# Heads 4 to 7 of the decay exponents moved between the halves of a relation product, and all decay weighing moved ahead of the relation rows

### What is the reference?

```python
x = x + L0_gnn(layernorm(x), adj, W, a)          # graph attention          ("b1" in the kernel)
x = x + L0_ffn(layernorm(x), ...)                # Mamba2 block, one chunk  ("b2")
x = x + L1_gnn(layernorm(x), adj, weight, bias)  # relational graph product ("b3")
x = x + L1_ffn(layernorm(x), ...)                # mixture of 8 experts, top 1

# L0_ffn: per head the decay matrix, one exponential for every pair of tokens (8 heads)
dA = einsum('bclh,h->bhcl', dt, A); Lmat = exp(segsum(dA))
Y_diag = einsum('bcln,bcsn,bhcls,bcshp->bclhp', C, B, Lmat, xdt)
# L1_gnn: 4 relations
masks = (relation == rel_ids); h = einsum('rbnm,bmd->rbnd', masks, x)
y = einsum('rbnd,rdo->bno', h, weight) + bias
```

### What does the change do?

Four things move; no arithmetic is changed. On TensorE the second tile's relation product is cut after two of its four relations, the exponents of heads 4 to 7 stand in the gap, and the second half follows the turned probabilities. On ScalarE the copy of the turned probabilities (`probT`) comes after decay 7 in place of decay 3. On VectorE the weighing of the last two pairs of heads comes before the relation rows in place of behind their statistics. The relation rows still wait for the whole relation product.

```diff
-                    if h == 3 and b1_ is not None:
+                    if h == H - 1 and b1_ is not None:
                         act.wait_ge(prob_turned, b1_ + 1)
                         need(act, hp_made, b1_)
                         copy(probT[:], bank[0][:, :]).then_inc(probT_ready, 1)
...
-                    weigh(range(0, 2), b2_)
+                    weigh(range(0, 4), b2_)
                 if b3_ is not None:
                     dve.wait_ge(gy_made, b3_ + 1)
...
                     deviation(3, row[:, :, 0:D], ch4, b3_)
-                if b2_ is not None:
-                    weigh(range(2, 4), b2_)
                 if b1_ is not None:
                     dve.wait_ge(prob_ready, b1_ + 1)
...
-            def relate(t):
-                for r in range(R):
+            def relate(t, relations=range(R)):
+                for r in relations:
...
                     expo(range(0, 4), b2_, b1_)
                 if b3_ is not None:
-                    relate(1).then_inc(gy_made, 1)
+                    relate(1, range(0, 2))
+                if b2_ is not None:
+                    expo(range(4, H), b2_, b1_)
                 if b1_ is not None:
                     pe.wait_ge(prob_ready, b1_ + 1)
...
                     ins.then_inc(prob_turned, 1)
-                if b2_ is not None:
-                    expo(range(4, H), b2_, b1_)
+                if b3_ is not None:
+                    relate(1, range(2, R)).then_inc(gy_made, 1)
```

### What does the profiler show before the change?

The page is one execution under the profiler, slowest core; times in us unless marked ns, Lnnn a source line. Parts: engine busy times, 40 slices in busy tenths (PEclk is TensorE's granted clock), DMA queues, the critical chain, the costliest instruction groups (busy, mean ns, idle before and its releaser), DMA issues.

```text
span 3760.9 us, 64659 instructions
## 1 busy us (share of the span) xinstructions
PE 3502.7 (93%) x20028; PEld 2903.9 (77%) x20028; DVE 2575.5 (68%) x7429; ACT 1770.9 (47%) x3625; POOL 1809.6 (48%) x2010
## 2 busy tenths in 40 slices
PE   5999999999999999999999999999699999999998
PEld 3777777777777777777777777777588888888887
DVE  4778787778778788787777887787534444444444
ACT  2555565556556555555555555555223233232322
POOL 2445445444544545454454445455345454554543
PEclk8999999999999999999999999999899999999999
DMA  3111111111111111111111111111055555555654
GB/s 99 35 34 45 39 34 37 40 40 34 45 39 34 37 41 39 34 45 39 34 36 39 42 34 45 39 34 36 19 189 194 190 194 194 196 194 191 194 193 133
DMA packets 165993, 301.82 MB, mean 80 GB/s; under 512 B 37376, under 2 KB 138240, under 8 KB 147776
## 3 DMA queue, kind: packets, MB, share of 16 engines
q0 software_dynamic: 38272, 196.40, 15.3%
q1 hardware_dynamic: 92864, 71.37, 6.2%
q10 hardware_dynamic: 34816, 33.56, 2.8%
HBM read 248.61 MB, written 52.65 MB: 80 GB/s over the span
## 4 chain that ended last, share of the span: by engine, by line
PE 68%; DVE 12%; issue 7%; POOL 7%; ACT 5%; SPq 0%; DMA 0%; DVEq 0%; ACTq 0%; POOLq 0%
PE bank L1271 13%; PE bank L1285 13%; PE bank L1062 12%; PE bank L1056 8%; PE bank L1225 6%; PE bank L1142 5%; POOL masks L443 3%; POOL row L429 2%; DVE conv L779 2%; DVE y L929 2%; PE bank L1167 2%; DVE y L934 2%; POOL rstd L429 2%; ACT L602 1%; PE bank L1102 1%
## 5 line engine op out<-in xcount | busy, mean ns | idle before, releaser
L699 ACT ACTIVATE decay<-bank,w_up 128x256 f32<-128x256 f32 x568 | 268.9, 473 | 700.0 <-PE bank L1271 700.0
L1056 PE MATMUL bank<-xn1T,w_in 128*128 128x256 f32 x2304 | 533.5, 384 | 32.3 <-ACT dt_ln L602 27.8
L1056 PEld LDWEIGHTS bank<-xn1T,w_in 128*128 128x128 f32 x2304 | 429.9, 191 | 101.5 <-ACT dt_ln L602 29.4
L1271 PE MATMUL bank<-zs,w_up 128*128 128x256 f32 x2272 | 503.7, 380 | 0.6 <-ACT zs L564 0.6
L1285 PE MATMUL bank<-w_dn,decay 128*128 128x256 f32 x2272 | 502.1, 379 | 0.0
L779 DVE SCALAR_TENSOR_TENSOR conv<-bank,conv_w,conv 128x255 f32<-128x255 f32 (+2 forms) x960 | 461.1, 480 | 33.0 <-ACT conv L569 0.4
L1271 PEld LDWEIGHTS bank<-zs,w_up 128*128 128x128 f32 x2272 | 432.8, 191 | 60.0 <-issue 0.9
L1062 PE MATMUL bank<-w_rel,hT 128*128 128x256 f32 x2048 | 469.6, 382 | 0.7 <-ACT hT L564 0.7
L1285 PEld LDWEIGHTS bank<-w_dn,decay 128*128 128x128 f32 x2272 | 426.2, 190 | 55.1
L443 POOL TENSOR_SCALAR masks<-adjt_sb 128x512 fp32r<-128x512 int32 x256 | 429.9, 1694 | 5.4
L1005 DVE TENSOR_TENSOR hT<-bank,w_dn 128x256 f32<-128x256 f32 x142 | 60.3, 425 | 536.1 <-PE bank L1285 536.1
(11 more groups left out here) (220 smaller groups left out, 6312.3 us busy)
## 6 DMA issues: line engine op xcount, KB each, us to landing
token_rows<-row SPq DMA_DIRECT2D x64, 258.0 KB, 2.6
adj_sb<-in_adj SPq DMA_DIRECT2D x64, 256.0 KB, 2.9
x_sb<-in_x ACTq DMA_DIRECT2D x64, 256.0 KB, 2.8
xT_sb<-in_xT ACTq DMA_DIRECT2D x64, 256.0 KB, 3.0
adjt_sb<-in_adjT SPq DMA_DIRECT2D x64, 256.0 KB, 3.0
out<-row SPq DMA_DIRECT2D x64, 256.0 KB, 2.2
w_in<-token_rows,idc POOLq DMA_INDIRECT x142, 4.8
out<-hT,ids POOLq DMA_INDIRECT x142, 2.4
```

The source lines that it names most:

```text
L699: nc.scalar.activation(hid(f), bank[f % 4][:, 0:GROUP], ACT.Relu, bias=b1[q % 2][:, f:f + 1]).then_inc(hid_ready, 1)
L1056: ins = mm(dst, w_in[:, k, first:first + P], xn1T[:, k, :], start=k == 0, stop=k == DK - 1)
L1271: ins = mm(bank[f % 4][:, 0:GROUP], w1[i][:, k, f * P:(f + 1) * P], xgT[:, k, :], start=k == 0, stop=k == DK - 1)
```

### How fast was the old version?

| what | value |
|---|---|
| time, median of 3 runs (lowest to highest) | 3761.22 us (3758.22 to 3763.49) |
| the profiled execution: its own time, its span | 3762.64 us, 3760.9 us |
| mean granted TensorE clock | 0.975 of full speed |
| busy share of the span: TensorE, VectorE, ScalarE, GpSimd | 93%, 68%, 47%, 48% |
| the two rounds looked at | from 1500 to 1542 us, and from 1542 to 1584 us; the second closes a group of experts' routing |
| TensorE's wait for normalised rows to turn (L1051), 300 to 2700 us | 85.1 us in 114 waits, the longest 1.1 us |
| product with w_proj (L1225): median and mean of one | 379 ns, 451 ns |

### Faster or slower?

The kernel needs nearly the same time, 0.21% less.

| | before | after |
|---|---|---|
| time, median of 14 runs each (lowest to highest) | 3761.63 us (3757.60 to 3769.04) | 3754.96 us (3753.18 to 3757.48) |
| ratio | | 0.9979, 95% interval 0.9972 to 0.9986 |
| span of the profiled execution | 3760.9 us | 3755.8 us |
| granted clock, mean | 0.975 | 0.975 |
| TensorE's wait at the turns of normalised rows, 300 to 2700 us | 85.1 us | 79.3 us |

The change made the kernel 6.7 us faster, 0.21%. The mean clock of the two profiled executions is the same.

A forecast was written before the change was run, and what follows sets the result against it. TensorE was taken to wait for normalised rows, set by VectorE's order of work. TensorE's last turn 0.1 us later over 62 rounds gave 6 us, and 3766 us was taken; range 3732 to 3795 us.

The forecast's parts named there:

- slower as the likelier side: Whole kernel: slower by over 0.2% given chance 0.42, within 0.2% 0.25, faster by over 0.2% 0.33.
- VectorE trades one wait for another: VectorE waits for decays, not the relation product; relation rows start 1.8 us later, attention rows within 0.2 us of before.
- GpSimd loses its slack: GpSimd's second rstd, formerly after 0.99 us idling, starts later; TensorE's last turn likeliest 0.1 us later a round, 0.4 at worst.
- The clock can outweigh the sum: TensorE's clock, falling to 0.50 behind its waits, could move the time more than the summed terms, some 25 us.
- one dip in three: Half-clock dips behind TensorE's waits: if as little as one in three goes or comes, some 25 us either way.

### Why the forecast of a small loss was wrong, and where the 6.7 us came from

The kernel went from 3761.63 to 3754.96 us, ratio 0.9979 (0.9972 to 0.9986). The forecast was 3766 us, with a range of 3732 to 3795 us that held the time, and slower as the likelier side.

**The main cause is TensorE's clock, not the time that the new order saves.** When TensorE's two waits for normalised rows in each round were filled with unused products, no stretch of half clock (1.2 GHz) was left in the 57 rounds looked at, in either kernel, and the two took 3738.63 and 3737.95 us. So the changed order by itself is worth 0.7 us, within the runs' spread. The other 6 us of the measured 6.7 come by difference, from another set of runs, and lie in where and how half clock falls. It isn't less of it: the mean clock is 0.975 in both profiled executions. In the kernel before, half clock began in 23 of 57 rounds, of both kinds, seven times as a double stretch of 6.8 us. In the changed kernel it fell in 28 rounds, 26 of them rounds that close a routing group, nearly always as a single stretch of 3.4 us. There one costs less, about 0.4 us in either kernel (41.2 us against 40.8 us without it in the changed one). In the kernel before, a single stretch outside the routing rounds cost 0.8 to 0.9 us, and a double one 1.8 us in a routing round and 2.3 us (43.2 us against 40.9) in another. Over the 57 rounds this is 2345.5 against 2336.1 us with the clock as it fell, and 2322.3 against 2320.9 us with the waits filled; at the length of their rounds without half clock, the unfilled kernels would take 2321.5 and 2321.4 us.

**VectorE trades one wait for another: right, and a little better or worse than forecast by the kind of round.** The forecast said that the relation rows would start 1.8 us later, with 1.83 us of weighing no longer behind them, and the attention rows within 0.2 us of before. Measured, from the start of the second relation product: relation rows 1.63 us later in a round without routing and 2.05 us in a routing round, attention rows 0.30 us sooner and 0.13 us later. With the weighing alone put back behind the statistics the attention rows started 1.6 us later and the kernel took 3914.05 us, part of it by more half clock (445 us in the run, where the changed kernel has 192), so that order does decide when TensorE can go on.

**GpSimd loses its slack: right in kind, wrong in size, and this made the sign of the sum.** The forecast had the first reciprocal deviation take 1.16 us as before, and TensorE's last turn 0.1 us later in each of 62 rounds, 6 us (3761 and 6 make 3767 us, where the forecast took 3766). The deviation took 0.72 us, as the weighing no longer ran beside it; with the weighing put back beside it, it took 1.39 us. Against the forecast's 1.16 us that took 0.44 us out of GpSimd's chain, and the last turn came 0.24 us sooner in rounds without routing. In the routing rounds the weighing of the last two pairs took 2.24 us and not the 1.83 us that the forecast had, everything behind it moved, and the last turn came 0.18 us later. These nearly cancel: 28 times -0.24 and 29 times 0.18 are -1.5 us, where +6 was forecast.

**The clock can outweigh the sum: right, but put at nothing in the sum and treated as a coin.** The forecast named the clock and widened the range for it, with some 25 us for one dip in three, but the 3766 us hold no term for it; in this result it was 6 of the 6.7 us. The 25 us were too large as well: all half clock of the 57 rounds together cost 24.0 us before and 14.7 us after. Stretches were counted as if each cost the same, and where one falls, and whether it is doubled, was what counted. That could not be worked out from the rows, and no rule for it came out: a single filling product, which cut one wait from 1.05 to 0.42 us, left half clock in 27 rounds, all single and in routing rounds, and 3753.29 us against 3756.73 us (ratio 0.9993, 0.9983 to 1.0002). That the time lay inside the range is luck, not working: the range was wide enough for either sign.

**What stays open.** Why the changed order draws half clock to routing rounds. There TensorE waits 1.05 and 0.50 us for rows, against 0.64 and 0.50 us in the others, and where the wait was 2.04 us (the weighing put back) all 57 rounds had half clock; the run with one filling product, with equal waits for rows in both kinds of round (0.42 and 0.44 us), still had it in routing rounds only. Nor does every wait of that size bring it: with the waits for rows filled, one of about 1.05 us for ScalarE or VectorE was left in each round without routing, and these kept the full clock. How large the gain is elsewhere is open too: in the two later sets of runs the kernel before took 3757.25 and 3756.73 us (medians), and the changed one 3755.50 us in a single run. The kernel before doesn't keep one pattern either: in a second trace its 57 rounds took 2336.5 us, 9.0 us less than in the first and only 1.4 us more than the changed kernel's in its second trace. So the 6 us of the clock are measured for the 14 runs of each kernel compared here, and no run shows that they return.

The Trainium skill, page "TensorE: Matmul & The Clock Gate", section "A second HAM failure mode: psum-queue depth-cycling", describes a kernel whose many short pauses between groups of matmuls make the clock swing between half and full. The page puts these pauses down to the cycling through PSUM banks; here they are waits for rows, and the traces agree on what follows them: the waits for rows were 0.4 to 1.1 us each, and filling them took every half-clock stretch out of the rounds.

### What carries over to other kernels?

Where the likely effect of a reordering is under a few tenths of a per cent and the trace shows stretches of half clock, measure both versions once more with TensorE's waits filled by unused products: that parts the order of work (here 0.7 us) from the clock (here the other 6 us). Trace each version twice, too: two traces of the same kernel differed by 9.0 us in the rounds. The filling itself was worth more than the change, 3738.63 against 3757.25 us. When work moves from behind a wait to in front of it, look at what it will then run beside: the same weighing slowed GpSimd's deviation in one place and its masks in the other.

### What did the runs show of the hardware?

- TensorE was busy 93% of the time and still lost its full clock: 1.5 us of waits for normalised rows in a round of 41 us (2.7 us of idle time in all), none over 1.1 us, went with stretches of 3.4 or 6.8 us at half clock in 22 to 32 of 57 rounds, in four traces of the two kernels.
- The filling product of 128x256 in fp32 is two matmul instructions in the trace, 0.70 us for the pair when it stands alone, not the 0.24 us planned, which is the spacing of single instructions in a long row of them (16 in 3.72 us).
- VectorE's weighing and GpSimd's work slow each other. From 300 to 2620 us GpSimd's masks, first before and then after, went from 1697 to 1835 ns each (one mask takes 1.48 us with no weighing beside it and up to 2.27 us with two):

```profile
L443 POOL TENSOR_SCALAR masks<-adjt_sb 128x512 fp32r<-128x512 int32 x224 | 376.6, 1697 | 4.7
```

```profile
L443 POOL TENSOR_SCALAR masks<-adjt_sb 128x512 fp32r<-128x512 int32 x226 | 411.3, 1835 | 4.7
```

  The reciprocal deviation of the relation rows took 1.16 to 1.54 us beside the weighing and 0.72 us without it, and two weighings beside the masks took 1.83 us in some rounds and 2.24 us in others. The Trainium skill, page "GPSIMD Engine Reference", section "1. Specifications", says that GpSimd shares its SBUF interfaces with VectorE, with contention when a VectorE instruction reads two SBUF inputs. The weighing is such an instruction, and these rows agree.
